# A second attention in three stages, with float32 scores on 32 rows, in a fused decoder layer

### What does this kernel compute?

```python
x = x + self_attention(layernorm(x))              # causal, 100 x 100 scores a head
x = x + cross_attention(layernorm(x), ctx)        # Q = x Wq.T + bq, K = ctx Wk.T + bk, V = ctx Wv.T + bv
                                                  # softmax(Q K.T / sqrt(32)) V, 100 x 361 scores a head, then Wo, bo
x = x + moe(layernorm(x))                         # 8 experts, the best 2 of each token, and a shared expert
```

### What was edited?

In the second attention the scores are made from unsplit float32 queries and keys, each head from its own 32 rows of the array, and nothing of them goes to DRAM. There are two buffers of probabilities (the second lies in `v`'s reserve). Step n on TensorE now holds the scores of n, the values of n - 2, a front unit, the first quarter of a key product, two transposes of n - 1, the other quarters, the third transpose. VectorE takes the maximum of n first and then norms the probabilities of n - 1. The low halves of all second weights and contexts, the output bias and the row norm go from GpSimd to VectorE, the high halves of the later contexts from GpSimd to ScalarE; ScalarE evacuates the queries of the first three pairs, VectorE the rest of the queries and all keys.

```diff
-        P = sb("probs", [T, 4, SP])
+        P = [sb("probs_0", [T, 4, SP]), P_second]
...
-        kp = at("kp", [96, 4, 4, SP], F32R, packs_at + 2 * 11584)
-        qp = at("qp", [96, 2, 4, 4, T], F32R, packs_at + 2 * 11584 + 23168)
+        kf = [at(f"keys_{i}", [128, 4, SP], F32, where) for i, where in enumerate((self_end + 2048, packs_at + 2 * 11584))]
+        qf = at("queries", [128, 4, B * T], F32, nat_at)
...
+        for n in range(NSELF):
+            b, g = divmod(n, NG)
+            front = {0: [("XV", b, 2)], 1: [("XV", b + 1, 0)], 2: [("XO", b - 1, 0)], 3: [("XV", b + 1, 1)]}[g]
+            if b == 0:
+                front = [[("XV", 1, 0)], [("XV", 1, 1)], [("Q", QP - 1, 0)], [("Q", QP - 1, 2)]][g]
+            keys = [("K", b + 1, g)] if b + 1 < B else []
+            if b + 1 == B and g in (1, 3):
+                front = []
+            behind = {0: [("X2", QP - 1, 0), ("X2", QP - 1, 1)], 2: [("Q", QP - 1, 1)], 3: [("Q", QP - 1, 3)]}.get(n, [])
+            cross_slots.append((add(*front), add(*keys), add(*behind)))
...
 GpSimd, for each piece of a weight or context
-                raw = piece_raw(i)
-                if i < act_pieces:
-                    pool.wait_ge(late_hi, i + 1)
-                else:
-                    piece_free(pool, i)
-                    pool.wait_ge(stage_in[i % 2], 16 * (i // 2 + 1))
-                    own(nc.gpsimd.tensor_copy(hi, raw))
-                nc.gpsimd.tensor_tensor(lo, raw, hi, ALU.subtract).then_inc(late_split, 1)
...
 ScalarE
+            for s, (front, keys, behind) in enumerate(cross_slots):
+                n = NSELF + s
+                if s >= 2:
+                    heads_out(n - 2)
+                if s % NG == 3 and s >= 7:
+                    late_std(s // NG - 1)
+                if n in piece_slot:
+                    piece_high(piece_slot[n])
+                exps(n)
+                if s > 0:
+                    tail_high(n - 1, range(3))
+                if x3_row(s) is not None:
+                    third_high(x3_row(s))
+                for u in behind:
+                    unit_high(u)
...
 VectorE
+                if kind in ("Q", "K"):
+                    dve.wait_ge(unit_mm, i + 1)
+                    nc.vector.tensor_scalar(dst[0], src, bias, None, ALU.add).then_inc(unit_out, 1)
+                    return
...
+            def piece_low(i):
+
+                src, cols, hi, lo, waits = pieces[i]
+                dve.wait_ge(late_hi, i + 1)
+                nc.vector.tensor_tensor(lo, piece_raw(i), hi, ALU.subtract).then_inc(late_split, 1)
...
+                rowmax(n)
...
+                if s > 0 and x3_row(s - 1) is not None:
+                    third_low(x3_row(s - 1))
+                if s > 0:
+                    norm_probs(n - 1)
+                later_units(front)
+                if s > NG and s % NG == 1:
+                    second_bias(s // NG - 1)
+                    heads_split(n - 2)
...
+                if xn3_row(s) is not None:
+                    third_rows_normed(xn3_row(s))
+                if n in piece_slot:
+                    piece_low(piece_slot[n])
+                for u in keys:
+                    unit_low(u)
+                for u in behind:
+                    unit_low(u)
...
 TensorE, scores of the second attention
-                    pe.wait_ge(q_loaded[b % 2], 16 * 3 * (b // 2 + 1))
-                    pe.wait_ge(kpacked[g // 2], 16 * 3 * (b + 1))
+                    unit_done(pe, ("Q", b // 2, g))
+                    unit_done(pe, ("K", b, g))
                     pe.wait_ge(exp_ok, n)
...
-                        last = nc.tensor.matmul(bank[j][0:T, 0:SP], qp[:, b % 2, j, g, :], kp[:, j, g, :], start=True, stop=True)
+                        head = slice(32 * j, 32 * j + 32)
+                        last = nc.tensor.matmul(bank[j][0:T, 0:S], qf[head, g, T * b:T * (b + 1)], kf[b % 2][head, g, 0:S],
+                                                start=True, stop=True)
...
 TensorE, the steps of the second attention
+            for s, (front, keys, behind) in enumerate(cross_slots):
+                n = NSELF + s
+                scores(n)
+                if s >= 2:
+                    if (n - 2) % NG == 0:
+                        v_ready(n - 2)
+                    values(n - 2)
+                for u in front:
+                    unit(u)
+                if s == 0:
+                    unit(keys[0])
+                else:
+                    if keys:
+                        unit(keys[0], inside=lambda: transposes(n - 1, (0, 1)))
+                    else:
+                        transposes(n - 1, (0, 1))
+                    transposes(n - 1, [2])
+                if x3_row(s) is not None:
+                    third_rows(x3_row(s))
+                for u in behind:
+                    unit(u)
```

More of the change, by code:

```diff
@@ L258, in decoder_layer @@
         late_guess = sem("late_guess")
+        late_rstd = sem("late_rstd")
         late_xn = sem("late_xn")
@@ L280, in decoder_layer @@
         packed = [sem(f"packed{i}") for i in range(2)]
[L281 to L284, removed]
+        heads_kept = sem("heads_kept")
         late_hi = sem("late_hi")
@@ L414, in decoder_layer @@
         hi_units = [u for u in units if u[0] not in ("O", "XO", "V", "XV")]
+        hi_units = [u for u in hi_units if u[0] not in ("Q", "K")]
         hi_at = {u: i for i, u in enumerate(hi_units)}
+        kept_units = [u for u in units if u[0] == "Q" and u[1] < QP - 1]
+        kept_at = {u: i for i, u in enumerate(kept_units)}
+        out_at = {u: i for i, u in enumerate([u for u in units if u not in kept_at])}
         x_units = [u for u in units if u[0] in ("X", "X2")]
@@ L439, in ctx_pieces @@
             elif b == 1:
-                w = ("stored", 16 * 2)
+                w = ("scores", 24)
             else:
@@ L451, in decoder_layer @@
         act_pieces = len(pieces)
+        ctx_pieces(2)
         weight_pieces("wo", xwo_d, xwo, ("unit", unit_at[("O", B - 1, 0)]))
-        for b in range(2, B):
+        for b in range(3, B):
             ctx_pieces(b)
@@ L459, in decoder_layer @@
         PIECE_SLOT = 19
+        piece_slot = {PIECE_SLOT + i: i for i in range(act_pieces)}
+        for b in range(2, B):
+            for i in range(2):
+                piece_slot[NSELF + 4 * b - 7 + i] = piece_at[("cx", b, i)]
+        for i in range(2):
+            piece_slot[NSELF + 3 + i] = piece_at[("wo", i)]
         def nchunks(n):
@@ L468, in x3_row, with xn3_row @@
             return s // NG - 2 if s % NG == 1 and s > 2 * NG else None
+        def xn3_row(s):
+            return s // NG - 1 if s % NG == 3 and s >= 7 else None
         ring = []
@@ L497, in heads_bank, with unit_done, units_done @@
             return bank[6] if n < NSELF else bank[7]
[L499 to L505, removed]
+        def unit_done(eng, u):
+            if u in kept_at:
+                eng.wait_ge(heads_kept, kept_at[u] + 1)
+            else:
+                eng.wait_ge(unit_out, out_at[u] + 1)
+        def units_done(eng, n):
+            eng.wait_ge(heads_kept, sum(1 for u in units[:n] if u in kept_at))
+            eng.wait_ge(unit_out, sum(1 for u in units[:n] if u in out_at))
         def piece_free(eng, i):
@@ L678, in store_row @@
                                  xn_late[:, b % 2, :]).then_inc(row_stored[b % 2], 16)
[L680 to L690, removed]
+            for b in range(4):
+                store_row(b)
             sp.wait_ge(unit_mm, max(unit_at[("K", B - 1, 3)], unit_at[("XV", B - 1, 2)]) + 1)
@@ L763, in third_norm @@
                 own(nc.gpsimd.tensor_scalar(t3[:, c], t2[:, c], -0.5, 1.5, ALU.mult, ALU.add))
[L764 to L776, removed]
+                nc.gpsimd.tensor_tensor(rstd[:, c], t3[:, c], r0[:, c], ALU.mult).then_inc(late_rstd, 1)
+            for i in range(len(pieces)):
+                if i >= 2:
+                    pool.wait_ge(late_split, i - 1)
+                load(i)
                 for b in range(4, B):
@@ L876, in unit_high @@
                 kind, a, b = u
-                if kind in ("O", "XO", "V", "XV"):
+                if u not in hi_at and u not in kept_at:
                     return
@@ L883, in unit_high @@
                     act.wait_ge(qk_stored[b // 4], 16 * 2 * a)
-                if kind == "Q" and a < 2:
+                if kind == "Q" and a == 0:
                     for i in range(2):
                         act.wait_ge(qk_stored[i], 16 * 2 * QP)
-                if kind == "Q" and a >= 2:
-                    act.wait_ge(q_stored[a % 2], 64 * (a // 2))
-                if kind == "K" and a >= 1:
-                    act.wait_ge(k_stored[b // 2], 16 * 2 * a)
-                if bias is None:
+                if u in kept_at:
+                    nc.scalar.activation(dst[0], src, ACT.Identity, bias=bias).then_inc(heads_kept, 1)
+                elif bias is None:
                     nc.scalar.activation(dst[0], src, ACT.Copy).then_inc(unit_hi, 1)
```

(168 more changed lines are left out.)

208 lines of the change are left out of this document (37 added, 171 removed).

### What does the profiler show before the change?

The page is one execution under the profiler, slowest core; times in us unless marked ns, Lnnn a source line. Parts: engine busy times, 40 slices in busy tenths (PEclk is TensorE's granted clock), DMA queues, the critical chain, the costliest instruction groups (busy, mean ns, idle before and its releaser), DMA issues.

```text
span 677.2 us, 12421 instructions
## 1 busy us (share of the span) xinstructions
PE 587.1 (87%) x4155; PEld 479.7 (71%) x4155; DVE 457.1 (67%) x942; ACT 362.4 (54%) x1006; POOL 182.7 (27%) x183
## 2 busy tenths in 40 slices
PE   4859999969899885998989899997797989999980
PEld 3758878748787674877777777785576867777760
DVE  4765766786754664567676767665646699898945
ACT  3336656555444234555555555566432379898820
POOL 0140200144201593005050504110540225444510
PEclk9959999985899998899999999999588999999996
DMA  8874735384248675547474846574499213322246
GB/s 274 246 205 142 189 111 126 115 200 109 51 110 186 164 174 157 142 112 189 115 188 119 216 115 182 146 184 121 174 367 359 99 32 109 100 98 96 93 151 257
DMA packets 45594, 107.05 MB, mean 158 GB/s; under 512 B 13819, under 2 KB 16891, under 8 KB 44387
## 3 DMA queue, kind: packets, MB, share of 16 engines
q1 hardware_dynamic: 39342, 84.90, 44.7%
q0 software_dynamic: 5632, 20.62, 9.8%
q10 hardware_dynamic: 564, 0.82, 0.4%
HBM read 72.56 MB, written 33.75 MB: 157 GB/s over the span
## 4 chain that ended last, share of the span: by engine, by line
PE 50%; DVE 15%; ACT 13%; issue 9%; DMA 7%; POOL 2%; ACTq 1%; DVEq 1%; SPq 1%; POOLq 0%
PE bank L1487 18%; PE scores L1487 17%; ACT probs L913 9%; PE bank L1579 8%; DVE probs L1187 6%; PE bank L1610 2%; DMA pk<-qk_scratch_lo 2%; ACT probsT L903 1%; DMA sums<-results_by_choice 1%; DMA rows_by_choice<-xn_late 1%; ACT w_0hi L1009 1%; PE scores L1550 1%; POOL results_by_choice L833 1%; DVE rowmax L1176 1%; DVE x_res L1465 1%
## 5 line engine op out<-in xcount | busy, mean ns | idle before, releaser
L913 ACT ACTIVATE probs<-scores,negmax 100x100 f32<-100x100 f32 (+1 forms) x256 | 112.2, 460 | 11.8 <-DVE negmax L1179 11.8
L903 ACT ACTIVATE probsT<-bank 128x400 f32<-128x400 f32 (+1 forms) x128 | 61.8, 501 | 72.0 <-PE bank L1579 70.9
L1187 DVE TENSOR_SCALAR probs<-probs,rowrec 100x100 f32<-100x100 f32 (+1 forms) x256 | 87.8, 406 | 2.3
L1579 PE MATMUL bank<-ident,probs 100*128 100x100 f32 (+2 forms) x512 | 69.3, 271 | 20.6 <-DVE probs L1187 19.0
L1579 PEld LDWEIGHTS bank<-ident,probs 100*128 100x128 f32 (+2 forms) x512 | 56.5, 157 | 35.3 <-DVE probs L1187 30.3
L1183 DVE RECIPROCAL rowrec<-rowsum 100x4 f32<-100x4 f32 x64 | 11.4, 178 | 97.2 <-ACT probs L913 97.1
L1176 DVE TENSOR_REDUCE rowmax<-scores 100x4 f32<-100x400 f32 (+1 forms) x64 | 70.9, 1108 | 2.6 <-PE scores L1550 2.0
L1487 PE MATMUL bank<-cx,xwk 128*128 128x362 f32 x360 | 71.3, 350 | 0.0
L1487 PE MATMUL bank<-xwv,cx 128*128 128x512 f32 (+1 forms) x264 | 66.5, 401 | 0.0
L1487 PEld LDWEIGHTS bank<-cx,xwk 128*128 128x128 f32 x360 | 63.1, 201 | 0.3 <-issue 0.3
L913 ACT ACTIVATION_READ_ACCUMULATOR probs<-scores,negmax 100x1 f32 x256 | 55.0, 215 | 0.0
(11 more groups left out here) (290 smaller groups left out, 1487.1 us busy)
## 6 DMA issues: line engine op xcount, KB each, us to landing
kp<-k_scratch_hi SPq DMA_DIRECT2D x32, 362.0 KB, 5.0
raw<-in_w SPq DMA_DIRECT2D x8, 1024.0 KB, 9.3
stage<-in_ctx POOLq DMA_DIRECT2D x16, 362.0 KB, 3.7
k_scratch_hi<-knat SPq DMA_DIRECT2D x16, 362.0 KB, 2.7
k_scratch_lo<-knat SPq DMA_DIRECT2D x16, 362.0 KB, 3.3
kp<-k_scratch_lo SPq DMA_DIRECT2D x16, 362.0 KB, 6.7
raw<-in_w SPq DMA_DIRECT2D x8, 512.0 KB, 8.9
sums<-results_by_choice SPq DMA_DIRECT2D x8, 512.0 KB, 7.1
```

Of the source, the lines that this page charges most:

```text
L903: nc.scalar.activation(PT[n % 2][0:kc, c, :], bank[4 + ci % 2][0:kc, 0:4 * T], ACT.Copy).then_inc(pt_hi, 1)
L913: last = nc.scalar.activation(P[:, j, probs_col(n):probs_col(n) + src.shape[-1]], src, ACT.Exp, bias=nb[:, j:j + 1], scale=SCALE, accum_ou ...
L1187: last = nc.vector.tensor_scalar(P[:, j, c0:c0 + width], P[:, j, c0:c0 + width], rr[:, j:j + 1], None, ALU.mult)
L1579: last = nc.tensor.transpose(bank[4 + ci % 2][0:kc, T * j:T * (j + 1)], P[:, j, probs_col(n) + 128 * c:probs_col(n) + 128 * c + kc], ident ...
```

### How fast was the old version?

| | |
|---|---|
| time, median of 3 runs | 685.39 us (685.05 to 691.02) |
| the profiled execution's own time | 679.08 us |
| its span | 677.2 us |
| TensorE matmul busy | 587.1 us (87%) |
| TensorE weight load busy | 479.7 us (71%) |
| VectorE busy | 457.1 us (67%) |
| ScalarE busy | 362.4 us (54%) |
| GpSimd busy | 182.7 us (27%) |
| matmuls of the second attention's scores (L1560) | 222.5 to 489.8 us from the start |

### Did it help?

The edit saved 5.3% of the run time.

The new kernel takes 650.94 us (median of 4 runs, 648.0 to 652.17) where the kernel before took 685.22 us beside it (685.03 to 691.02). The ratio is 0.9474, with a 95% interval of 0.9415 to 0.9533: faster by 5.3%, some 34 to 36 us. The two profiled executions are nearer to each other: 679.08 and 652.17 us, spans 677.2 and 649.9 us, 27.3 us apart.

The account below looks back on a forecast made before the run. With the loop of latencies opened, TensorE's own work should set the pace. Of 31 us idle about 8 stay and 2 go to added evacuations, so 21 us off 685.4: 664 us, range 650 to 682.

Parts of the forecast that it names:

- How much idle time goes: TensorE in the second attention: of 31 us idle (20.8 main stretch, 10.2 entry), about 8 us stay.
- the 32-row float32 scores run side by side: Second attention's scores: if four row strips run side by side, a score group costs about its former 0.90 us.
- The rival: Scores run one after the other, 2.7 us instead of 0.90 in 32 steps: 722 us; slower by over 1% had 0.09.
- idle time counted at face value, plus 2 us for evacuations: Second attention: about 8 of 31 us idle stay, 2 us go to added evacuations, leaving 21 us off.
- the loop made all of the idle time: Second attention: transposes, key product, exponentials and norm wait in turn, key product every 7.75 us; TensorE idles 31 us.
- The base of the sum: Whole kernel: the time of 685.4 us from which the forecast took 21 us off.

### Why was the prediction right in its direction and too small?

The main cause of the gain is that TensorE no longer idles in the second attention, and with that no longer falls to half clock. In the profiled executions its idle time there fell from 30.5 to 7.2 us and its busy time from 236.6 to 228.6 us. Two causes of the old idle time are shown, and each is worth a good part of the gain. One is GpSimd's work beside VectorE's norms: with 12 subtractions on GpSimd whose results nobody reads, and nothing else changed, the new kernel took 666.24 instead of 650.94 us. The other is the old order of the step, a loop of transposes, key product, exponentials and norm: with it, and GpSimd left quiet, the kernel took 668.32 us, of which 8.3 us lie in two steps with a stall at the entry that the kernel before did not have. What is left, 1.6 to 9.9 us, was not measured by itself; it may be the unsplit scores and the missing trip through DRAM.

The forecast was 664 us, 21 us less than before; measured were 650.94 us, 34 us less, and by the ratio (0.9474) the new kernel lies at 649 us, just under the low end of the range.

- **How much idle time goes: right in size.** The prediction said 31 us of idle time, of which 8 would stay. The traces show 30.5 and 7.2 us. Its cause was right only in part, as said below.
- **That the 32-row float32 scores run side by side: right.** Eight instructions took 0.87 us; the four packed ones before took 0.90 us. The rival, in which they run one after the other for 2.7 us a step and the kernel takes 722 us, fell.
- **The term that failed in size: idle time counted at face value, plus 2 us for evacuations.** The sum took off only the idle time and added 2 us of work. But TensorE's busy time in the stage fell by 8.0 us, though one more output product (4.3 us) lies in it. Before, the first five steps ran at a mean clock of 0.88 and the last ones at 0.62; after, at 1.00 and 0.84. In the run with dead work on GpSimd a wait of 2.52 us was followed by a stretch at clock 0.50, in which nine key matmuls took 3.06 us instead of about 1.5 to 1.75. A stall there costs its length and then the slow matmuls behind it. So this term was off by about 10 us, the largest single miss.
- **The step whose cause failed in part: that the loop made all of the idle time, and GpSimd's work mattered only as load on VectorE.** The loop was real. In the 23 middle steps the old order with a quiet GpSimd took 182.0 us, the new order with dead work on GpSimd 179.8 us, both changes together 174.1 us and neither 187.5 us: 8 us for the order, 5.8 us for GpSimd. But the prediction put nothing on what GpSimd does to the norms, and with the dead work alone 15.3 us came back. It also took the 7.75 us from one key product to the next for the loop's price, where an ordinary step gained only 0.25 us (7.75 to 7.5). The largest part of the idle time lay at the entry and in one step of each batch, which lasted 10.0 us: there the four norms took 3.26 us instead of 1.36, while GpSimd split a context, and TensorE waited 2.06 us. VectorE's busy share (145 of 222 us) looked like room and hid that its operations were being held.
- **The base of the sum.** The rows came from an execution of 679.08 us, the sum started from the median of 685.4 us. The kernel before, run again, spread from 680 to 690 us with a mean clock between 0.926 and 0.905 (in a later round from 677.5 to 685.6 us); the new kernel's four executions keep to 648 to 652 us at 0.93 to 0.94. The profiled pair differs by 27 us, the medians by 34 us. These 7 us were not in the sum.
- **Not foreseen, and against the gain:** from the start of the last scores to the end the new kernel needs 194.1 us instead of 188.4. 3.5 us of this are lost before the router's logits, where its last tails come two steps behind the scores, which is the likely reason but was not tested; the other 2.2 us are lost in the experts, and the cause stays open. These 5.7 us hid a part of the other errors: 21 us forecast, 0.3 us more idle time gone, 10 us of busy time, 1.7 us before the stage and minus 5.7 us behind it make the 27.3 us of the profiled pair, and the base adds 7 us to reach 34 us.

### What carries over to other kernels?

When steps of a pipeline are of unequal length, look at the long ones first: their start times, side by side, show in a minute what a mean over the stage hides. An operation on GpSimd is not free because GpSimd is idle otherwise; if VectorE has an operation from SBUF to SBUF on the path at the same time, test with dead work on GpSimd what it costs before moving anything. And price a wait of TensorE with the slow matmuls behind it, and take the base of a sum from the same kind of execution as its rows.

### What did the runs show of the hardware that I had not expected?

- 17.7 us of subtractions on GpSimd, read by nobody, cost the kernel 15.3 us. VectorE's norms from SBUF to SBUF were held (1.36 to 3.10 us for four), its maximum from PSUM was not (1.65 us beside a whole subtraction of 1.39 us).
- One wait of TensorE of 2.52 us, at a place where the new kernel waits 0.8 us at most, made a step longer by 4.7 us (13.1 instead of 8.4 us), since the matmuls behind it ran at half clock.
- The kernel before, with its idle gaps, spread over 680 to 690 us in 29 executions of one round, the slower ones mostly at a lower mean granted clock. The new kernel, almost without gaps, kept to 648 to 652 us; that is only four executions.
